# A ring of 17 slots instead of 13 for gathered rows, and 4 KB instead of 16 KB for DMA descriptors

## The diff under test

The ring gets 17 slots, so that a gather waits for the row 17 places back (for the first rows of a tile: for the last row of the tile before in the same slot). A slot is 3072 bytes of a partition, so the ring grows by 12,288 bytes, and the space kept in each partition for the descriptors of the gathers falls by as many.

```diff
-RING = 13
+RING = 17
+DMA_SCRATCH = 4096
...
-    nc = bacc.Bacc("TRN2", target_bir_lowering=False, num_devices=1)
+    nc = bacc.Bacc("TRN2", target_bir_lowering=False, num_devices=1, dynamic_dma_scratch_size=DMA_SCRATCH)
```

## The computation

```python
h = act(jnp.einsum('btd,cd->btc', hidden_states, W_up) + b_up)
h = jnp.einsum('btc,pc->btp', h, W_down) + b_down
...
scores, idx = lax.top_k(sim, K_PER_HEAD)
...
sc, pk = lax.top_k(all_scores, K_PER_HEAD)
indices = jnp.take_along_axis(all_indices, pk, axis=-1)
de = down_embed[indices]
ue = up_embed[indices]
z = jnp.einsum('btd,bthkd->bthk', h, de)
z = act(z * jax.nn.softmax(sc, axis=-1))
out = jnp.einsum('bthk,bthkd->btd', z, ue)
```

## The kernel as it stood

| | before |
|---|---|
| median of 3 runs | 3207.41 us (3200.35 to 3208.52) |
| profiled execution | 3203.99 us, span 3202.2 us |
| busy PE, DVE, ACT, POOL | 89%, 86%, 65%, 65% |
| granted TensorE clock | 0.955 |
| DMA queue of the gathers | 805.44 MB, 76.0% of 16 engines' span |
| chain that ended last | PE 53%, DVE 13%, POOL 12%, DMA 10%, issue 6%, ACT 6% |
| gather (L276) | 2048 times, mean 1019 ns on POOL, median 4.6 us from issue to landing |
| first gather | 157.7 us after the start |

### One profiled run, no edit

How to read it: one execution, slowest core, us unless ns; L and a number is a source line. 1 busy time by engine, 2 the same in 40 slices (tenths; PEclk the granted TensorE clock), 3 DMA queues, 4 the chain that set the end, 5 groups by cost and what they waited for, 6 DMA issues and landing times.

```text
span 3202.2 us, 45105 instructions
## 1 busy us (share of the span) xinstructions
PE 2849.8 (89%) x11904; PEld 1765.0 (55%) x11904; DVE 2747.5 (86%) x10096; ACT 2077.5 (65%) x6577; POOL 2087.6 (65%) x2056
## 2 busy tenths in 40 slices
PE   8998898998989999999899889899889999899964
PEld 4565555555545655555555555565555565555531
DVE  3478889998989898889898888989888989888986
ACT  4466766666676666676666676666676666667632
POOL 0067666667666667666666766766766666766676
PEclk9999999999999999999999999999999999999986
DMA  8078888888888888888888888888888878888887
GB/s 292 11 262 279 273 274 271 266 284 280 271 274 274 268 273 289 270 274 266 263 269 290 273 275 271 273 266 283 281 267 277 267 262 280 283 270 272 267 296 270
DMA packets 189857, 856.78 MB, mean 268 GB/s; under 512 B 36192, under 2 KB 39392, under 8 KB 189088
## 3 DMA queue, kind: packets, MB, share of 16 engines
q0 software_dynamic: 163840, 805.44, 76.0%
q1 hardware_dynamic: 19104, 34.87, 3.1%
q10 hardware_dynamic: 6656, 13.60, 1.1%
HBM read 845.38 MB, written 8.39 MB: 267 GB/s over the span
## 4 chain that ended last, share of the span: by engine, by line
PE 53%; DVE 13%; POOL 12%; DMA 10%; issue 6%; ACT 6%; POOLq 0%; ACTq 0%; SPq 0%; DVEq 0%
PE bank L463 13%; POOL ring L276 12%; DMA ring<-embed,idx 10%; PE bank L500 9%; PE bank L359 7%; PE bank L473 5%; DVE bank L1143 5%; PE bank L339 4%; PE bank L488 3%; PE bank L368 3%; PE bank L441 3%; DVE ring L1129 3%; ACT xc L679 2%; PE bank L376 1%; ACT raw L676 1%
## 5 line engine op out<-in xcount | busy, mean ns | idle before, releaser
L276 POOL DMA_INDIRECT ring<-embed,idx x2048 | 2086.3, 1019 | 1101.8 <-issue 516.5
L1129 DVE SCALAR_TENSOR_TENSOR ring<-ring,hcur 128x256 f32<-128x256 f32 x2048 | 813.8, 418 | 177.5 <-DMA ring<-embed,idx 174.1
L1143 DVE SCALAR_TENSOR_TENSOR bank<-ring,coef,bank 128x512 f32<-128x512 f32 x1248 | 935.2, 749 | 7.7 <-DVE bank L1143 0.5
L645 ACT ACTIVATE coef<-prob,zp 128x1 f32<-128x1 f32 x2048 | 456.0, 286 | 595.3 <-DVE ring L1129 589.2
L500 PE MATMUL bank<-ring,diag_c 128*128 128x512 f32 x1472 | 735.2, 629 | 113.3 <-ACT diag_c L654 96.6
L463 PE MATMUL bank<-zs,w_up 128*128 128x128 f32 x4096 | 513.0, 291 | 68.9 <-ACT zs L767 65.5
L463 PEld LDWEIGHTS bank<-zs,w_up 128*128 128x128 f32 x4096 | 507.1, 206 | 109.9 <-ACT zs L767 90.9
L500 PEld LDWEIGHTS bank<-ring,diag_c 128*128 128x128 f32 x1472 | 270.0, 197 | 399.7 <-issue 238.0
L974 DVE SCALAR_TENSOR_TENSOR xc<-raw,taps,xc 128x128 f32<-128x128 f32 x960 | 265.1, 343 | 106.6 <-ACT xc L679 106.5
L654 ACT ACTIVATE diag_c<-cst,coef 128x128 f32<-128x128 f32 x736 | 260.5, 395 | 50.7 <-PE bank L500 38.2
L339 PE MATMUL bank<-w_in,ut 128*128 128x512 f32 (+1 forms) x768 | 286.3, 524 | 5.0 <-ACT seg L667 4.9
(11 more groups left out here) (144 smaller groups left out, 3492.9 us busy)
## 6 DMA issues: line engine op xcount, KB each, us to landing
ring<-embed,idx POOLq DMA_INDIRECT x2048, 4.6
ring<-uT SPq DMA_DIRECT2D x4, 2048.0 KB, 14.1
ut<-uT SPq DMA_DIRECT2D x32, 256.0 KB, 6.4
zs<-u SPq DMA_DIRECT2D x32, 256.0 KB, 5.7
out<-acc SPq DMA_DIRECT2D x32, 256.0 KB, 4.7
w_up<-W_upT ACTq DMA_DIRECT2D x1, 4096.0 KB, 12.9
w_in<-W_in ACTq DMA_DIRECT2D x1, 2560.0 KB, 16.7
w_in<-W_in ACTq DMA_DIRECT2D x1, 2048.0 KB, 21.2
```

The costliest lines, as they stand in the source:

```text
L276: pool.indirect_dma_start(out=ring[:, k % RING, :], out_offset=None, in_=embed, in_offset=bass.IndirectOffsetOnAxis(ap=idx[:, half, k:k + ...
L645: m = act.activation(coef[:, k:k + 1], prob_v[:, k:k + 1], ACT.Silu, scale=zp[:, k:k + 1])
L1129: m = dve.scalar_tensor_tensor(out=ring[:, k % RING, 0:DP], in0=ring[:, k % RING, 0:DP], scalar=1.0, in1=hcur[:, :], op0=ALU.mult, op1=ALU ...
L1143: dve.scalar_tensor_tensor(out=total if n == len(DVE_ROWS) - 1 else running[:, :], in0=ring[:, k % RING, DP:ROW], scalar=coef[:, k:k + 1], ...
```

## On the chip

New time over old: 0.9561, so faster.

| | before | after |
|---|---|---|
| median of 8 runs | 3207.97 us (3200.21 to 3209.27) | 3064.41 us (3060.49 to 3069.17) |
| ratio | | 0.9561, 95% interval 0.9549 to 0.9573 |
| profiled span | 3202.2 us | 3067.5 us |

The kernel is 143.6 us faster. The forecast was 3120 us with a lower bound of 3065: the direction was right, the gain was taken too small (87 us against 143.6), and the median lies 0.6 us under that lower bound.

What follows compares the result with a forecast made beforehand. No engine alone was taken to set the time, but a cycle through PE, DVE and GpSimd's gathers; 2.8 us credited for each of 31 tiles took 87 us off 3207, giving 3120 us, range 3065 to 3182.

Steps and rivals of the forecast that it cites:

- the stops would be covered by four more rows of lead: GpSimd's gathers: four more slots let it run up to 4 x 1.25 = 5.0 us further ahead through its stops.
- only 2.8 us of these could be credited: Per tile: of 4.8 us left above PE's 90.3 us, 2.8 us credited for each of 31 tiles, 87 us.
- PE's 86.6 us of work: PE's busy time in one tile, scaled from 88.3 of 97 us to a tile of 95.1 us.
- 3.7 us wait for xdt: PE's wait per tile, 115.5 us in all, said to follow DVE's search and mostly not a gather.
- a floor of 90.3 us: Per tile on PE: 86.6 us of work plus 3.7 us waiting for xdt, leaving 4.8 us of 95.1.
- handovers: Small waits between engines, expected to keep nearly half of the 4.8 us a tile.
- DVE's 174.1 us of waits: DVE waiting for rows to land, 5.4 us a tile, most of it put where the next tile's first rows are needed.
- the 4 KB of descriptor space would cost nothing: Gather descriptors: at most 17 gathers can be open, at most 13 before, with no stop traced to the space.
- the strongest way to a slower kernel: If 4 KB fits only three gathers, one starts every 1.53 us, about 3300 us; chance of any slower result 0.07.

## Review

### Why the prediction was right in direction and the gain too small

**The cause of the measured gain.** Ahead of rows that PE consumes late (39 and 43 of 64) GpSimd stops until PE has freed their slots, then issues one gather every 1.25 us without a pause, and DVE catches up with it. With 17 slots GpSimd is four rows further down the list at the same stop, which PE ends at the same time after the add that makes h (15.78 us in both kernels). DVE's wait for gathered rows between the search and the next x1 fell from 4.22 to 0.63 us a tile, and the tile from 95.18 to 90.84 us: 4.34 x 31 = 134.5 us of the spans' 134.7. Undoing the lead in the last 12 rows of a tile and the first 13 of the next, with the 17 slots left in place, put the time back to 3171.94 us, against 3209 before; the 37 us still missing are mostly a shift of phase that the added waits bring: a second wait at row 52 of the kernel before, with 13 slots, by itself gave 3177.40 us, and both kernels show the gather of row 52 later (16.3 and 16.4 us after the add that makes h, 15.8 before) and the blocked gather shorter (2.0 us, 2.8 before). Undoing it in all the other rows instead left 3073.85 us, 96% of the gain. Two places more instead of four gave 3105.05 us.

**That the stops would be covered by four more rows of lead, some 5.0 us a tile:** right as a mechanism. The stops themselves stayed, four rows later (87.2 and 64.3 us at rows 56 and 60, after 116.6 and 61.1 at rows 52 and 56). The lead arrived at row 6 of the next tile as 4.27 us. Behind the second stop four gathers fewer are left, 5.3 us as the last four of a tile ran before; a new stop at row 0, behind a PE row, took 1.8 us of that (2.07 us to the gather before instead of 0.30), the gather that DVE's long multiply blocks gave 0.5 back (2.29 us instead of 2.77), and rows 0 to 5 another 0.2.

**That only 2.8 us of these could be credited, because PE's 86.6 us of work and its 3.7 us wait for xdt were a floor of 90.3 us, and nearly half of the rest would stay as handovers:** this is the step that failed. Of the 4.8 us above that floor 2.0 were kept back for handovers, on no row of the trace, and the tile fell by 4.34 us, to 90.84. That it stopped near 90.3 is luck, for the floor was added up wrongly: PE's wait for xdt fell to 0.5 us a tile, and what PE still waits, 5.8 us a tile in all, is mostly for other things (2.1 us for zs and 1.4 us for diag_c, both made by ACT). The wait for xdt was taken for a consequence of DVE's search, "mostly not after a gather". It was the gather's own delay, handed on. Behind that stands a misread place: DVE's 174.1 us of waits were put at the next tile's first rows, but rows 0 to 10 have 34.6 us of them and rows 53 to 63, the last four groups, 90.4 us (rows 59 and 60 alone 82.7). L1013, the line that ends PE's wait, is the gate at the end of the scan and comes on DVE after the dots of the last four groups. DVE's timeline before shows that:

```profile
1682.70 0.43 DVE L1129 SCALAR_TENSOR_TENSOR ring<-ring,hcur 128x256 f32<-128x256 f32 x1 [0.99 <-DMA ring<-embed,idx]
...
1684.71 0.42 DVE L1129 SCALAR_TENSOR_TENSOR ring<-ring,hcur 128x256 f32<-128x256 f32 x1 [1.58 <-DMA ring<-embed,idx]
...
1688.94 0.43 DVE L1129 SCALAR_TENSOR_TENSOR ring<-ring,hcur 128x256 f32<-128x256 f32 x1 [0.21 <-DMA ring<-embed,idx]
...
1691.69 1.28 DVE L1013 TENSOR_TENSOR xdt<-xdt,zs 128x512 f32<-128x512 f32 x2
```

and PE's, before and then after:

```profile
1693.03 1.15 PE L431 MATMUL bank<-cst,xdt 128*128 128x128 f32 x8 [3.87 <-DVE xdt L1013]
```

```profile
1628.12 1.09 PE L432 MATMUL bank<-cst,xdt 128*128 128x128 f32 x8 [0.48 <-DVE xdt L1014]
```

Three waits for rows, 2.78 us together, stand on DVE ahead of the gate, and PE waits for the gate. When DVE's waits went, PE's fell from 115.5 to 15.6 us in the span. An engine's idle time that is caused by what one removes is no floor. Nor was PE's work the limit of a tile: from h to x1 DVE was idle for 5.6 of 58.6 us, 4.22 of them for gathered rows, and of these 3.59 went. Had the 4.22 us been credited whole and nothing else, the forecast would have been 3207 - 31 x 4.22 = 3076 us.

**That the 4 KB of descriptor space would cost nothing:** right. With 13 slots and 4 KB the ratio was 1.001, interval 0.9999 to 1.0021. With it the strongest way to a slower kernel, a gather held back by a full space and some 3300 us, falls: after, four gathers were on the way at a time in the median and six at most (issued and not yet landed, as before), and GpSimd still issues every 1.25 us. No run has 17 on the way at once.

**What came along.** The granted clock of TensorE, a mean of 0.93 in the 26 us after the second stop before, was 1.00 after (the upper of its two levels, 2.4 GHz, throughout), and a matmul of the output projection took 599 instead of 634 ns in the mean. Before, PE had stood still for 3.87 us ahead of it. In that stretch the time did not hang on this: the chain of before runs there through POOL, DMA and DVE. In the part of a tile from x1 to h, which is mostly PE's projections and lost 0.42 us, the granted clock was 0.96 before and 0.97 after; whether that is the cause is not shown, since no run tried the clock by itself.

### What to carry to other kernels

Where a producer runs ahead through a ring and stops behind a consumer that frees slots late, look for the stop after which the other side catches up: slots matter by the rows that are ahead at that stop, and stops elsewhere cost little (9 us here, where they came back). An idle time used as a floor has to be followed to what ended it and from there to the waits in front of it on that engine, or the same delay is counted twice, once as gain and once as limit. A kernel with such chains is sensitive to phase: a shift of 0.6 us moved the time by 1%, so a control that holds only one thing back should be compared with one that shifts the same instruction and holds nothing.

### What was not expected of the hardware

A gather that GpSimd begins while DVE runs its 128x2048 multiply of two tiles in SBUF (2.29 us) does not end until 0.82 us after the multiply, wherever in it it began from 0.07 us on: 2.77 us long when it began 0.34 us in, 2.29 us when 0.82 us in, 2.02 us when 1.10 us in (means over 28 tiles of three kernels). One that began ahead of the multiply, or in its first 0.04 us, took 0.95 us as usual. So the gather is blocked, not slowed. The Trainium skill, page "SBUF — State Buffer", section "SBUF: two separate sides", says that DVE and GpSimd share a port pair and that this pair "is an exclusive lock, not a bandwidth split", also for a DVE operation with two SBUF inputs against a GpSimd one that reads SBUF. The trace agrees with the blocking of the gather by these durations. It shows none in the other order: after, the gather of row 62 began 0.43 us ahead of the multiply, and the two ran side by side for 0.5 us at their usual 0.95 and 2.29 us.

One more wait, on a row long since consumed, made the kernel before faster: 3177.40 us against 3207.78, ratio 0.9903, interval 0.9880 to 0.9926. It started one gather 0.6 us later, and the gather that the long multiply blocks then began later in it and was held for less.
